# Attention of an adaLN block with a mixture of experts: two heads in 64-row halves, two-bank units, masks by selector products

### Which function is being tuned?

```python
# x (4, 512, 128) f32; 16 heads of 8; 8 experts, top 2, capacity 320 of 2048 tokens
h = layernorm(x) * (1 + ca) + sa
Q, K, V = (proj(W_Q), proj(W_K), proj(W_V))        # each (4, 16, 512, 8)
Q, K = apply_rope(Q), apply_rope(K)
scores = einsum('bhsd,bhtd->bhst', Q, K) / sqrt(8)
scores = where(causal, scores, -inf)
out = einsum('bhst,bhtd->bhsd', softmax(scores), V)
x = x + ga * (out @ W_O.T)
h = layernorm(x) * (1 + cb) + sb
x = x + gb * moe(h)      # softmax router, top 2, rank <= capacity, gelu MLP 128-512-128
```

### Which lines change?

A unit now holds two banks: one for each of two heads, whose stacks lie in partitions 0 to 63 and 64 to 127 (`HALVES`, `ROWT`). Their products contract 48 rows (six piece products, not nine) or 50 with the maxima in two pieces. A group has five units. The causal mask is accumulated in PSUM by two products of a selector matrix and a 64-row mask, in both passes, and the maximum is a plain `tensor_reduce` over two banks. p1 and p2 share three pairs of banks in turn (`PAIRS`); pv takes one of the two other banks (`misc_banks`). The maxima go from SBUF to SBUF without DRAM between. The stacks are stored once for each piece and their repeated rows are made by the load.

```diff
-KROWS = PIECES * PIECES * DK
-MROWS = KROWS + PIECES
-MAXB, PROBB = 3, 2
+MPIECES = 2
+Q_ROWS = ((0, 3), (0, 2), (0, 1))
+KROWS = DK * sum(n for _, n in Q_ROWS)
+MROWS = KROWS + MPIECES
+HALVES = 2
+PAIR = GH // HALVES
+SLOTS_H = H // HALVES
+ROWT = P // HALVES
+PAIRS = 3
 HALF = SLOTS // 2
...
+UNIT_BLOCKS = [[(0, 4, 0)], [(1, 4, 0)], [(0, 3, 0), (0, 1, 3 * P)], [(1, 3, 0), (1, 1, 3 * P)], [(0, 2, 0), (1, 2, 2 * P)]]
+UNITS = len(UNIT_BLOCKS)
+BLOCK_AT = {(j, n): (u, col) for u, blocks in enumerate(UNIT_BLOCKS) for j, n, col in blocks}
+
+PV_ORDER = ((0, 2), (1, 4), (3, 4), (2, UNITS))
+
+NEG_SLOTS = (1, 3)
 PV_SLOTS = (8, 10, 12, 14, 16)
 DRAIN_SLOTS = (0, 2, 4, 6, 8)
...
-        for n in range(2 * UNITS):
-            if n % 2 == 0:
-                items += p1[n // 2:n // 2 + 1]
-            else:
-                items += p2[n // 2:n // 2 + 1]
+        for n in range(GAPS):
+            if n % 4 == 0:
+                items += p1[n // 4:n // 4 + 1]
+            elif n % 4 == 2:
+                items += p2[n // 4:n // 4 + 1]
             if g < GROUPS and n == 19:
                 items.append(("neg", g, 0))
             if 1 <= g <= GROUPS:
-                at = NEG_SLOTS if g < GROUPS else (0, 0, 0, 3)
-                items += [("neg", g - 1, i) for i in (1, 2, 3) if n == at[i - 1]]
-                if n == at[3]:
+                if n == NEG_SLOTS[0]:
+                    items.append(("neg", g - 1, 1))
+                if n == NEG_SLOTS[1]:
...
+def misc_banks():
+
+
+    bank, turn, uses, held, last = {}, {}, [0] * MISCB, None, 0
+    for it in SCHEDULE:
+        if it[0] in IN_MISC or it[0] == "pv" and it[2] == 0:
+            last = 1 - last if held is None else 1 - held
+            bank[it], turn[it] = last, uses[last]
+            uses[last] += 1
+            if it[0] == "pv":
+                held = last
+        elif it[0] == "ot":
+            held = None
+    return bank, turn
+
+
+MISC_BANK, MISC_TURN = misc_banks()
+
+
+def pair_users():
+
+    users = [it for it in SCHEDULE if it[0] in ("p1", "p2")]
+    return {it: (n % PAIRS, users[n - PAIRS] if n >= PAIRS else None) for n, it in enumerate(users)}
+
+
+PAIR_OF = pair_users()
...
-        ps = ctx.enter_context(nc.psum_tensor("ps", [P, MAXB + PROBB + 1 + MISCB, S], F32))
-        ps_max = ps[:, 0:MAXB, :]
-        ps_o = ps[:, MAXB + PROBB, :]
-        ps_misc = ps[:, MAXB + PROBB + 1:, :]
+        ps = ctx.enter_context(nc.psum_tensor("ps", [P, HALVES * PAIRS + MISCB, S], F32))
+        ps_misc = ps[:, HALVES * PAIRS:, :]
...
         def store_piece(queue, b, side, i):
-            if side == 0:
-                queue.dma_start(piece_q[b, :, i, :], piece[0][:, i, :]).then_inc(piece_st[0], 16)
-            else:
-                queue.dma_start(piece_k[b, i], piece[1][:, i, :].unsqueeze(1).broadcast_to([P, PIECES, S])
-                                ).then_inc(piece_st[1], 16)
-
-        def load_stack(queue, b, side, h0, h1, done):
-
-            n = DK * PIECES
-            for j in range(PIECES):
-                heads = (piece_q[b], piece_k[b, j])[side].rearrange("(h d) i t -> (d i) h t", d=DK)
-                queue.dma_start((stack_q, stack_k)[side][b % 2][j * n:(j + 1) * n, h0:h1, :], heads[:, h0:h1, :]
-                                ).then_inc(done, 16)
-
-        STACK_LD = 16 * 2 * PIECES
+            for a in range(HALVES):
+                queue.dma_start(piece_dram[side][b, a, i].rearrange("d s t -> s d t"),
+                                piece[side][a * ROWT:(a + 1) * ROWT, i, :]).then_inc(piece_st[side], 16)
+
+        def load_stack(queue, b, side, s0, s1, done):
+
+            for a in range(HALVES):
+                row = a * ROWT
+                for i, (lo, n) in enumerate(Q_ROWS):
+                    to = (stack_q, stack_k)[side][b % 2][row:row + n * DK, s0:s1, :]
+                    if side == 0:
+                        rows = piece_dram[0][b, a, lo:lo + n, :, s0:s1, :].rearrange("i d s t -> (i d) (s t)")
+                    else:
+                        rows = piece_dram[1][b, a, i, :, s0:s1, :].rearrange("d s t -> d (s t)")
+                        rows = rows.unsqueeze(0).broadcast_to([n, DK, (s1 - s0) * S])
+                    queue.dma_start(to, rows).then_inc(done, 16)
+                    row += n * DK
+
+        STACK_LD = 16 * 2 * HALVES * len(Q_ROWS)
...
                 elif it[0] == "mtr":
                     g = it[1]
-                    b, h0 = g // NG, (g % NG) * GH
+                    b, s0, n = g // NG, (g % NG) * PAIR, MPIECES * PAIR * NT
                     sp.wait_ge(freed(it), reads(it))
-                    sp.dma_start(mrow_dram[g].rearrange("i n s -> (i n) s"), neg_t[g % 2][:, :]
-                                 ).then_inc(mrow_st[g % 2], 16)
-                    sp.wait_ge(mrow_st[g % 2], 16 * (g // 2 + 1))
-                    sp.dma_start(stack_q[b % 2][KROWS:MROWS, h0:h0 + GH, :],
-                                 mrow_dram[g].rearrange("i (h n) s -> i h (n s)", h=GH)).then_inc(mrow_ld[g % 4], 16)
+                    for a in range(HALVES):
+                        row = a * ROWT + KROWS
+                        sp.dma_start(stack_q[b % 2][row:row + MPIECES, s0:s0 + PAIR, :]
+                                     .rearrange("r h (n s) -> r (h n) s", s=P), neg_t[g % 2][a * n:(a + 1) * n, :]
+                                     ).then_inc(mrow_ld[g % 4], 16)
...
+            def use_pair(it):
+                before = PAIR_OF[it][1]
+                if before is not None:
+                    kind, g, u = before
+                    pe.wait_ge({"p1": s1_free, "p2": exp_done}[kind], UNITS * g + u + 1)
+                return pair(it)
+
+            top, bottom = spread[:, ROWT:3 * ROWT], spread[:, 0:P]
+
+            def scores(to, u, parts, mask_parts):
+
+
+                for n, (j, tiles, col) in enumerate(UNIT_BLOCKS[u]):
+                    for a in range(HALVES):
+                        left, right = parts(a, j, tiles)
+                        nc.tensor.matmul(to[:, a, col:col + tiles * P], left, right, start=n == 0, stop=False,
+                                         skip_group_check=True)
+                for select, lo, hi, mask, at in mask_parts:
+                    for a in range(HALVES):
+                        r = slice(a * ROWT, (a + 1) * ROWT)
+                        cols = [(col if mask is mask_kq else col + (tiles - 1) * P) // P for _, tiles, col in UNIT_BLOCKS[u]]
+                        n, step = len(cols), max(cols[-1] - cols[0], 1)
+                        diagonals = to[:, a, :].rearrange("p (n s) -> p n s", s=P)[:, cols[0]:cols[-1] + 1:step, lo:hi]
+                        last = nc.tensor.matmul(diagonals, select[r, :], mask[r, 0:n, at:at + hi - lo], start=False,
+                                                stop=select is bottom, skip_group_check=True)
+                return last
+
+            Q_MASKS = ((top, 0, P, mask_qk, 0), (bottom, ROWT, P, mask_qk, 0))
+            K_MASKS = ((top, 0, ROWT, mask_kq, ROWT), (bottom, 0, P, mask_kq, 0))
...
-                    if n >= MAXB:
-                        pe.wait_ge(s1_free, n - MAXB + 1)
-                    for j, tiles, col in UNIT_BLOCKS[u]:
-                        h, q = (g % NG) * GH + j, tiles - 1
-                        last = nc.tensor.matmul(ps_max[:, n % MAXB, col:col + tiles * P],
-                                                stack_q[b % 2][0:KROWS, h, q * P:(q + 1) * P],
-                                                stack_k[b % 2][0:KROWS, h, 0:tiles * P], start=True, stop=True)
-                    last.then_inc(s1_full, 1)
+
+                    def parts(a, j, tiles):
+                        r, q = slice(a * ROWT, a * ROWT + KROWS), tiles - 1
+                        return (stack_q[b % 2][r, s0 + j, q * P:(q + 1) * P], stack_k[b % 2][r, s0 + j, 0:tiles * P])
+
+                    scores(use_pair(it), u, parts, Q_MASKS).then_inc(s1_full, 1)
...
-                    bank, before = prob_bank(n)
-                    if before is None:
-                        pe.wait_ge(s1_free, UNITS * GROUPS)
-                    elif before >= 0:
-                        pe.wait_ge(exp_done, before + 1)
-                    for j, tiles, col in UNIT_BLOCKS[u]:
-                        h, kc = (g % NG) * GH + j, NT - tiles
-                        nc.tensor.matmul(ps[:, bank, col:col + tiles * P],
-                                         stack_k[b % 2][0:MROWS, h, kc * P:(kc + 1) * P],
-                                         stack_q[b % 2][0:MROWS, h, kc * P:S], start=True, stop=False)
-                        last = nc.tensor.matmul(ps[:, bank, col:col + P], ident_b[:, :], mask_kq[:, :],
-                                                start=False, stop=True)
-                    last.then_inc(s2_full, 1)
+                        pe.wait_ge(mrow_ld[g % 4], 16 * HALVES * (g // 4 + 1))
+                        pe.wait_ge(ones_ld, 16 * 2 * HALVES)
+
+                    def parts(a, j, tiles):
```

(163 more changed lines are left out.)

13 lines of the change are left out of this document (6 added, 7 removed).

### Where does the old version spend its time?

One profiled execution on the slowest core, in us unless ns is written; L12 is line 12 of the kernel. 1 busy time (PEld: TensorE's weight loads), 2 busy tenths in 40 slices (PEclk: granted clock), 3 DMA queues, 4 the chain that ended last, 5 costly groups with the idle time before them and its releaser, 6 DMA issues. The chain is left out here.

```text
span 417.4 us, 6531 instructions
## 1 busy us (share of the span) xinstructions
PE 303.9 (73%) x2142; PEld 184.7 (44%) x2142; DVE 268.3 (64%) x1008; ACT 155.9 (37%) x289; POOL 156.4 (37%) x187
## 2 busy tenths in 40 slices
PE   3367847839989888997698999976306999999300
PEld 2113314323434443344453545345305999999300
DVE  4599997426996749799649798435744555441045
ACT  2200043324565536275435654751103344333040
POOL 5341292000380013364213024538640166657622
PEclk9985555686988969799968999995557999999855
DMA  5087559760426700038600001411034054312182
GB/s 164 17 238 140 46 171 278 167 113 6 118 79 169 135 5 1 5 103 185 149 4 3 2 17 44 128 40 39 22 97 116 6 158 157 116 52 65 37 221 81
DMA packets 41655, 38.53 MB, mean 92 GB/s; under 512 B 4513, under 2 KB 37834, under 8 KB 41622
## 3 DMA queue, kind: packets, MB, share of 16 engines
q1 hardware_dynamic: 37606, 28.65, 27.9%
q0 software_dynamic: 3584, 9.07, 7.3%
q10 hardware_dynamic: 432, 0.39, 0.3%
HBM read 21.40 MB, written 17.12 MB: 92 GB/s over the span
## 5 line engine op out<-in xcount | busy, mean ns | idle before, releaser
L1038 DVE CUSTOM_DVE_ANT_0 ps<-ps,mask_qk 128x512 f32<-128x512 f32 (+3 forms) x256 | 120.5, 515 | 42.6 <-PE ps L684 41.1
L881 ACT ACTIVATE probs<-ps 128x512 f32<-128x512 f32 x160 | 92.6, 602 | 95.5 <-PE ps L711 94.5
L684 PE MATMUL ps<-stack_k,stack_q 72*128 72x512 bf16 (+3 forms) x256 | 73.1, 356 | 29.8 <-DVE mx L1038 15.1
L708 PE MATMUL ps<-stack_q,stack_k 75*128 75x512 bf16 (+3 forms) x256 | 74.7, 333 | 12.2 <-DMA stack_q<-mrow_dram 7.8
L602 POOL DMA_INDIRECT back_dram<-probs,dst x40 | 42.1, 1052 | 45.6 <-DVE probs L1176 35.9
L726 PE MATMUL ps<-probs,v_sb 128*32 128x256 f32 (+3 forms) x512 | 53.1, 488 | 1.4 <-ACT probs L881 1.4
L708 PEld LDWEIGHTS ps<-stack_q,stack_k 75*128 75x128 bf16 x256 | 26.6, 104 | 60.5 <-issue 28.7
L711 PE MATMUL ps<-mask_kq,ident_b 128*128 128x128 bf16 x256 | 51.9, 234 | 0.0
L594 POOL DMA_INDIRECT slot_dram<-h,slot x32 | 32.1, 1003 | 42.4 <-DVE slot L1132 33.7
L684 PEld LDWEIGHTS ps<-stack_k,stack_q 72*128 72x128 bf16 x256 | 23.9, 110 | 53.8 <-DVE mx L1038 26.8
L917 ACT ACTIVATE probs<-ps,b_t 128x640 f32<-128x640 f32 x32 | 25.4, 796 | 39.8 <-PE ps L798 38.9
(11 more groups left out here) (156 smaller groups left out, 444.7 us busy)
## 6 DMA issues: line engine op xcount, KB each, us to landing
piece_k<-piece SPq DMA_DIRECT2D x12, 384.0 KB, 3.0
stack_q<-piece_q SPq DMA_DIRECT2D x9, 384.0 KB
stack_k<-piece_k SPq DMA_DIRECT2D x9, 384.0 KB
slot_dram<-empty POOLq DMA_DIRECT2D x4, 660.0 KB, 6.8
probs<-slot_dram SPq DMA_DIRECT2D x8, 330.0 KB, 3.8
back_dram<-empty POOLq DMA_DIRECT2D x4, 512.0 KB, 7.4
rope_c<-in_L_ffn_W SPq DMA_DIRECT2D x8, 256.0 KB, 4.0
rope_s<-in_L_ffn_W SPq DMA_DIRECT2D x8, 256.0 KB, 3.0
```

What stands on the lines that cost most here:

```text
L684: last = nc.tensor.matmul(ps_max[:, n % MAXB, col:col + tiles * P], stack_q[b % 2][0:KROWS, h, q * P:(q + 1) * P], stack_k[b % 2][0:KROWS, ...
L708: nc.tensor.matmul(ps[:, bank, col:col + tiles * P], stack_k[b % 2][0:MROWS, h, kc * P:(kc + 1) * P], stack_q[b % 2][0:MROWS, h, kc * P:S] ...
L881: nc.scalar.activation(probs[:, g % 2, u * S:(u + 1) * S], ps[:, prob_bank(n)[0], :], ACT.Exp, scale=SCALE).then_inc(exp_done, 1)
L1038: last = nc.vector.tensor_tensor_reduce(score, score, mask_qk[:, S - w:S], 1.0, BIG, ALU.add, ALU.max, mx[g % 2][:, to:to + 1])
```

### What were the times without the change?

| what | value |
|---|---|
| median of three runs | 421.5 us (414.57 to 424.92) |
| the profiled execution's own time | 419.13 us |
| its span | 417.4 us |
| mean granted TensorE clock | 0.813 of full speed |
| TensorE matmul busy | 303.9 us, 73% |
| VectorE busy | 268.3 us, 64% |
| ScalarE busy | 155.9 us, 37% |
| GpSimd busy | 156.4 us, 37% |
| masked maxima of p1 (L1038), 256 instructions | 120.5 us, and 36.2 us for their accumulator reads |
| exponentials (L881), 160 instructions | 92.6 us |
| first p1 product, last p2 product | 29.5 us, 278.5 us |
| experts, first split of gathered slots | 314 us |

### What was predicted before the run?

No engine is full; in-order TensorE's work plus hand-overs set the pace. A group falls from 14.5 to about 11.3 us, 16 x 3.2 = 51 us, so 421.5 - 51 is about 371 us, range 342 to 405.

### Did it help?

Change in run time: +4.0%.

The changed kernel takes 436.4 us in the median of ten runs (428.14 to 440.39), the one before 415.2 in ten runs beside it. The ratios in this document compare only the fast runs of both kernels, which mean 431.6 and 415.1 us here: 1.040 times as long, 95% interval 1.033 to 1.046. The profiled execution of the new kernel took 437.79 us, at a mean granted clock of 0.771 against 0.813.

The account below looks back on a forecast made before the run.

Parts of the forecast that it names:

- one transfer less stands behind them: In attention's groups, one transfer less was to stand behind the row maxima; no size of its own was given.
- The second wait: TensorE's wait for the next batch's stacks, 12.1 us in three places, stays: loads shrink by a third, groups hiding them shorten too.
- The term of half as many hand-overs: In each attention group half the hand-overs, each with its semaphore delay, go: about 1.5 us a group.
- The base: In the 80 to 240 us stretch, about 11 groups of 14.5 us, some 230 us for all 16.
- VectorE's maxima: 256 masked maxima and their accumulator reads become 112 plain reductions: 95 us estimated for 157 busy.
- exponentials: On ScalarE, 160 exponentials of 600 ns become 80 of about 1.1 us, saving perhaps 6 us.
- the halves do overlap: On TensorE, score and mask products stream 8,192 columns a group if the halves overlap, for 12,288; overlap was expected.
- TensorE's busy time: Fewer streamed columns save 2 us a group at about 0.5 ns a column; more, smaller weight loads give part back.
- The experts: The part of the kernel from 314 us on doesn't change.
- The route named for slower: Halves run in turn: 2 us more columns, 2.4 us more weight loads a group, lower clock; about 445 us; slower 0.07.

### Why was the prediction wrong?

It forecast 371 us, 51 less than before, and the kernel became 4.0% longer instead (431.6 us against 415.1).

**The main cause** of the loss is two waits of TensorE that the change lengthened, each worth about as much as the loss. The first is a wait in program order. The product that transposes the split row maxima stands at slot 3 of a group's 20, with one unit between it and the piece that it needs. VectorE can finish the second piece of the maxima only after the two-bank maximum of the new group's first unit, 1.22 us. TensorE stood 26.5 us there in 15 places. With this product moved to slot 6 and nothing else changed the wait was 0.7 us and the time 415.2 us, 0.996 of the kernel before: the loss of some 17 us is gone. Before, the last piece was made at slot 3 and the product stood at slot 8, behind five more units. The prediction said of the maxima only that one transfer less stands behind them. That was so: score products had waited 7.8 us in four places for those rows, and no longer did. But it put the wait ahead of the transposing product at nothing, and this step failed.

**The second wait** is for the load of the stacks. The prediction held that it "stays", as the load is a third smaller and the groups that hide it are shorter. It rose from 14.3 to 36.3 us over the run, and this step failed too. At the first change of batch it rose from 6.45 to 19.63: the data came 7.9 us later (100.8 against 93.0 us) and TensorE was done with the batch before it about 5 us sooner. The load was issued 6.8 us later, as the stores ahead of it landed later, behind the fills of the scatter targets: it followed its last store by 9.4 us, and by 1.4 us in a kernel that had the fills elsewhere. And it took 19.3 us for 18.3 although it had a third fewer bytes: it was cut into transfers of 8 to 24 rows, and its last 12 us ran at 67 GB/s, where the old one moved 146 over 18 us. Splitting the repeated rows into transfers of eight rows took the kernel from 1.040 to 1.018 of the one before (425.6 us), some 9 us; this with the later product gave 404.5 us. The later product with one transfer of 48 rows for each half gave 398.3 us, a ratio of 0.951 for 0.996 with the later product alone, or some 19 us; its waits for stacks were 14.9 us. The bytes of a load were the wrong measure.

**The term of half as many hand-overs** (of banks of scores, from TensorE to the engine that reads them), priced at 1.5 us a group or 24 us from no row of the trace, was not seen, so the kernel stayed 27 us above the forecast even with both waits back near their old size (398.3 us). There TensorE is busy 275.1 of 397.0 us, 28.8 less than before, but idle 121.9 against 113.5. Its score products still wait for a maximum as much as they did, 18.2 us in 22 places for 15.1 in 17. Of the kernel before and then of this one:

```profile
PE ps L684 <- DVE mx L1038: 15.1, 17, 4.4
```

```profile
PE ps L672 <- DVE mx L1092: 9.8, 12, 1.9
PE ps L672 <- DVE mx L1088: 8.4, 10, 1.4
```

There are half as many hand-overs, but each maximum now lasts 1.22 us, for 0.70 and a read of 0.14, and both passes share three pairs of banks. That this is why the term came out empty is read from the trace and was not tested; the cause stays open.

**The base**, 14.5 us a group, holds. The transposed maxima are copied out once a group, and 15 groups lie between the first and the last copy: 14.5 us each before, 15.4 in the new kernel, 13.2 in the kernel of 398.3 us. So 1.3 us a group were saved there and not 3.2. The copies of the three kernels, in that order (the two times are the starts of the first and the last):

```profile
L894 ACT CAST neg_t<-ps x16: 246/259/259, 46.6 to 263.8; 48x128 bf16<-48x128 f32 x16
```

```profile
L950 ACT CAST neg_t<-ps x16: 238/255/256, 50.7 to 281.2; 32x128 bf16<-32x128 f32 x16
```

```profile
L947 ACT CAST neg_t<-ps x16: 237/239/254, 45.9 to 243.6; 32x128 bf16<-32x128 f32 x16
```

**Right were** the sizes of the work: VectorE's maxima 99.7 us for 95 estimated; exponentials 81.5 for 88; the halves do overlap (40 products of 489 ns in 9.9 us). TensorE's busy time fell by 16.3 us in the new kernel, and by 35.6 and 28.8 in those of 404.5 and 398.3 us, where its clock was higher: 1.0 to 2.2 us a group for 2 forecast. The Trainium skill, "TensorEngine Tiling (Array Packing)", section "Key Properties", says that tiles of the array work independently; the overlap agrees. The experts hardly changed: 104.7 us from their first product to the end before, 106.7 after. The route named for slower, halves that run in turn, did not happen: the loss came from order and loads, neither of which it held.

The clock was low where TensorE waited. In the 12 us in which all engines waited for the stacks it was at 0.50, that is 1.2 GHz, and the products behind it ran at that level. The mean was 0.813 before, 0.771 in the new kernel and 0.819 in the kernel with the later product and the transfers of eight rows (404.5 us). That the clock only followed the waits fits these numbers; no run tests it apart.

### What carries over to other kernels?

When units of a static schedule are made larger, go through every in-order wait between engines again and count its slack in the work ahead of it, not in slots; a tiny product on the in-order engine cost some 18 us here. Cost a load by the shape of its transfers and by when it can be issued, before its bytes: at the first change of batch the narrow transfers took 19.3 and 20.2 us, one of 48 rows for each half 12.1. When compute gets shorter, the stage that was hidden behind it comes out. Background transfers that are moved away from one stage may land on another: after the fills were moved onto the stores of the next batch, 12.63 + 0.48 us of waits were 6.05 + 9.77, and the time stayed.

### What was not expected of the hardware?

More engines did not make a narrow load faster. Key rows repeated three and two at a time moved 67 GB/s on 3.2 engines (share 0.20), some 21 GB/s each. As transfers of eight rows they moved 71 GB/s on 8.5 engines (share 0.53), 8.4 each. As 48 rows in runs of 1 KB they moved 165 GB/s. The last two differ in engines, rows and run length (8 KB and 1 KB) together, so which of them sets the rate stays open.
